# A mask as a penalty on ScalarE and TensorE, and two VectorE streams taken in turns

**Profile.** How to read it: one execution, slowest core, us unless ns; L and a number is a source line. 1 busy time by engine, 2 the same in 40 slices (tenths; PEclk the granted TensorE clock), 3 DMA queues, 4 the chain that set the end, 5 groups by cost and what they waited for, 6 DMA issues and landing times.

```text
span 5406.1 us, 66079 instructions
## 1 busy us (share of the span) xinstructions
PE 3769.9 (70%) x16088; PEld 2291.1 (42%) x16088; DVE 3567.8 (66%) x12821; ACT 2953.1 (55%) x7782; POOL 3838.0 (71%) x3654
## 2 busy tenths in 40 slices
PE   5345555668778867777788867777788846667766
PEld 2123333334445434445445534435445534444545
DVE  5687768877887687767777688767777745512211
ACT  4357545665565565575574565575575534434443
POOL 0377777777757677777777577777777777777773
PEclk6566666669879869868878868868879967878766
DMA  5244334342333343342343343342342222222220
GB/s 124 69 119 124 96 93 111 102 117 77 99 90 76 93 120 89 90 119 71 87 116 78 86 119 93 84 119 78 82 113 69 66 57 64 65 57 68 57 52 24
DMA packets 219537, 474.61 MB, mean 88 GB/s; under 512 B 76996, under 2 KB 89988, under 8 KB 218116
## 3 DMA queue, kind: packets, MB, share of 16 engines
q0 software_dynamic: 116736, 239.31, 17.4%
q1 hardware_dynamic: 102422, 231.08, 15.9%
HBM read 450.06 MB, written 20.05 MB: 87 GB/s over the span
## 4 chain that ended last, share of the span: by engine, by line
DVE 27%; PE 22%; POOL 21%; issue 14%; ACT 13%; DMA 2%; DVEq 1%; SPq 0%; POOLq 0%; ACTq 0%
POOL rows L684 21%; ACT rows L835 7%; PE small L1574 4%; DVE arena L1057 4%; PE wide L1542 3%; PE acc L1472 3%; PE s_bank L1484 2%; PE small L1558 2%; DVE arena L1046 2%; DVE arena L1040 2%; DVE hot_f L1224 2%; PE wide L1551 2%; DVE e_ring L1067 2%; PE wide L1410 1%; DVE rows L1306 1%
## 5 line engine op out<-in xcount | busy, mean ns | idle before, releaser
L684 POOL DMA_INDIRECT rows<-in_tables,row_i x3648 | 3837.5, 1052 | 1492.7 <-issue 1489.0
L835 ACT ACTIVATE rows<-rows,weight 128x128 f32<-128x128 f32 x3648 | 1088.9, 390 | 326.4 <-DMA rows<-in_tables,row_i 325.8
L1484 PE MATMUL s_bank<-turned_parts,select 128*128 128x384 bf16 x1920 | 480.8, 365 | 341.2 <-ACT e_ring L779 339.2
L1457 PE MATMUL ysum<-arena,fold 128*64 128x384 f32 x768 | 462.9, 696 | 272.6 <-DVE arena L1040 269.1
L1574 PEld LDWEIGHTS small<-rows,ident 128*128 128x128 f32 x3648 | 615.6, 261 | 58.0 <-issue 56.0
L1574 PE MATMUL small<-rows,ident 128*128 128x128 f32 x3648 | 628.6, 345 | 14.9 <-DVE rows L1306 14.7
L1472 PE MATMUL acc<-e_ring,t_ring 128*128 128x384 f32 x1280 | 601.6, 555 | 12.5 <-issue 12.5
L1306 DVE TENSOR_TENSOR rows<-rows 128x1024 f32<-128x1024 f32 x228 | 278.3, 1220 | 491.5 <-ACT rows L835 491.3
L1542 PE MATMUL wide<-k_t,q_t 64*128 64x512 f32 (+3 forms) x960 | 456.0, 594 | 94.4 <-issue 78.3
L1551 PE MATMUL wide<-ident,prob 128*128 128x128 f32 x1440 | 287.5, 346 | 312.6 <-ACT prob L821 312.0
L1067 DVE SCALAR_TENSOR_TENSOR e_ring<-m_bank,e_ring 128x384 f32<-128x384 f32 x640 | 352.0, 550 | 226.5 <-ACT e_ring L779 101.5
(11 more groups left out here) (175 smaller groups left out, 5672.4 us busy)
## 6 DMA issues: line engine op xcount, KB each, us to landing
b_ring<-bc_rows SPq DMA_DIRECT2D x192, 384.0 KB
c_ring<-bc_rows SPq DMA_DIRECT2D x192, 384.0 KB
rows<-in_tables,row_i POOLq DMA_INDIRECT x3648
t_ring<-in_dense_tables SPq DMA_DIRECT2D x160, 256.0 KB
bc_rows<-bc_f SPq DMA_DIRECT2D x48, 384.0 KB
arena<-in_x SPq DMA_DIRECT2D x11, 1024.0 KB, 9.9
arena<-in_x SPq DMA_DIRECT2D x3, 896.0 KB, 12.9
out<-out_s SPq DMA_DIRECT2D x36, 32.0 KB
```

Of the source, the lines that this page charges most:

```text
L684: nc.gpsimd.indirect_dma_start(rows[:, i % SLOTS, j, :], None, tables, bass.IndirectOffsetOnAxis(ap=row_i[:, g % AHEAD, at:at + 1], axis=0 ...
L835: last = nc.scalar.mul(rows[:, at, j, :], rows[:, at, j, :], weight[:, g % AHEAD, h, j:j + 1])
L1457: nc.tensor.matmul(ysum[DIM:P, 0:CH], fold[:], cy_r[u % 2], start=(p == 0), stop=(p == PAIRS - 1)).then_inc(y_summed, 1)
L1484: mm = nc.tensor.matmul(s_bank[:, 0:CH], select[:, c, :], turned_parts[:, n % 2, d, i, :], start=(i == 0), stop=(i == 2))
```

**Starting point.**

| | before |
|---|---|
| time, median of 3 | 5410.67 us (5403.39 to 5416.29) |
| profiled execution, its time and span | 5407.95 us, 5406.1 us |
| busy TensorE, matmuls | 3769.9 us, 70% |
| busy VectorE | 3567.8 us, 66% |
| busy ScalarE | 2953.1 us, 55% |
| busy GpSimd | 3838.0 us, 71% |
| chain that ended last | DVE 27%, PE 22%, POOL 21%, issue 14%, ACT 13% |

**Reference program.**

```python
sim = jnp.einsum('pbnhd,pkhd->pbnhk', q, pk_keys)          # 2 sides x 8 heads x 64 keys
scores, idx = jax.lax.top_k(sim, 16)
score = scores[0][..., :, None] + scores[1][..., None, :]  # 16 x 16 pairs
final_scores, pk_idx = jax.lax.top_k(score, 16)
final_scores = softmax(final_scores)
k = jnp.einsum('bnhk,bnhkd->bnhd', final_scores, keys_table[ind])
v = jnp.einsum('bnhk,bnhkd->bnhd', final_scores, values_table[ind])
attn = softmax(causal(jnp.einsum('bihd,bjhd->bhij', q, k)))
out = jnp.einsum('bhij,bjhd->bhid', attn, v) @ Wo

# the scan, for every state n and channel d:  h[l] = lam[l] * h[l-1] + bu[l],  y = sum_n c * h
lam = exp(sigmoid(u @ W_lam.T + b_lam) * (-8 * softplus(A)))
bu = b * u * sqrt(1 - lam ** 2 + 1e-6)
```

**Change tried.** The mask is no longer a product on VectorE. ScalarE makes a penalty, relu(16384 x (16.5 - rank sum)), from `m_bank`, in bf16, and TensorE adds it to the scores in `s_bank` with a fourth matmul by the identity; the scores are kept with the other sign, and the exponential takes them with scale -1. The rank sums are spread one tick ahead of the scores, and the table matmul follows one tick behind them, not two. On VectorE the scan ticks and the ranking pieces of a period are generators that yield after an operation, and are taken in turns; a wait for a ranking operation stands ahead of the next ranking operation, with a scan operation between. The halving comes after both.

```diff
-E_SLOTS = 3
+E_SLOTS = 2
+R_SLOTS = 2
+FAR = 16384.0
...
-DENSE_LAG = 3
+DENSE_LAG = 2
+CHUNK_TICKS = len(DENSE_HEADS) * KEY_CHUNKS
 DENSE = []
-for _k in range(DENSE_TICKS):
-    DENSE += [_k] + [None] * DENSE_LAG * ((_k + 1) % (len(DENSE_HEADS) * KEY_CHUNKS) == 0)
+for _k in range(0, DENSE_TICKS, CHUNK_TICKS):
+    DENSE += [None, *range(_k, _k + CHUNK_TICKS)] + [None] * DENSE_LAG
...
# ScalarE, dense_tick
-                    nc.scalar.activation(e_ring[:, k % E_SLOTS, :], s_bank[:, 0:CH], ACT.Exp).then_inc(e_ready, 1)
+                    nc.scalar.activation(e_ring[:, k % E_SLOTS, :], s_bank[:, 0:CH], ACT.Exp, scale=-1.0
+                                         ).then_inc(e_ready, 1)
+                k = dense_at(x, -1)
+                if k is not None:
+                    act.wait_ge(m_ready, k + 1)
+                    ring_free(act, s_ready, k - R_SLOTS + 1)
+                    nc.scalar.activation(r_ring[:, k % R_SLOTS, :], m_bank[:, 0:CH], ACT.Relu, bias=far_cut,
+                                         scale=-FAR).then_inc(r_ready, 1)
...
# VectorE
-            def dense_tick(x):
-
-                k = dense_at(x, 1)
-                if k is not None:
-                    dve.wait_ge(e_ready, k + 1)
-                    dve.wait_ge(m_ready, k + 1)
-                    e = e_ring[:, k % E_SLOTS, :]
-                    nc.vector.scalar_tensor_tensor(e, m_bank[:, 0:CH], CUT, e, ALU.is_gt, ALU.mult
-                                                   ).then_inc(masked, 1)
...
             def after(ins):

                 ranked[0] += 1
+                mine = ranked[0]
                 ins.then_inc(rank_step, 1)
-                dve.wait_ge(rank_step, ranked[0])
+                yield
+                dve.wait_ge(rank_step, mine)
                 plain(dve)
...
             def rank(pieces):
                 for g, (what, k) in pieces:
-                    RANK_PIECES[what](g, k)
+                    yield from RANK_PIECES[what](g, k)
+                    yield
+
+            def in_turn(*parts):
+
+                parts = list(parts)
+                while parts:
+                    parts = [part for part in parts if next(part, done) is not done]
...
-                for i, (ticks, dense, pieces, chores) in enumerate(periods):
-                    scan_ticks(ticks)
-                    for _, x in dense[:1]:
-                        dense_tick(x)
+                for i, (ticks, _, pieces, chores) in enumerate(periods):
+                    in_turn(scan_ticks(ticks), rank(pieces))
                     gap(i)
-                    rank(pieces)
                     if attending and i in (0, 3):
                         row_max(tt, old[i // 3])
-                    for _, x in dense[1:]:
-                        dense_tick(x)
...
# TensorE, spread_scores and spread_ranks
-                done = dense_at(x, 2)
+                done = dense_at(x, 1)
...
-                    pe.wait_ge(masked, done + 1)
+                    pe.wait_ge(e_ready, done + 1)
...
                     for i in range(3):
-                        mm = nc.tensor.matmul(s_bank[:, 0:CH], select[:, c, :], turned_parts[:, n % 2, d, i, :],
-                                              start=(i == 0), stop=(i == 2))
-                    mm.then_inc(s_ready, 1)
+                        nc.tensor.matmul(s_bank[:, 0:CH], select[:, c, :], turned_parts[:, n % 2, d, i, :],
+                                         start=(i == 0), stop=False)
+                    pe.wait_ge(r_ready, k + 1)
+                    nc.tensor.matmul(s_bank[:, 0:CH], ident_b[:], r_ring[:, k % R_SLOTS, :], start=False, stop=True
+                                     ).then_inc(s_ready, 1)
...
-                k = dense_at(x, 0)
+                k = dense_at(x, -1)
...
-                    ring_free(pe, masked, k)
+                    ring_free(pe, r_ready, k)
```

More of the change, by code:

```diff
@@ L179, in make_plan @@
         if k < len(DENSE):
-            units = len(DENSE_HEADS) * KEY_CHUNKS + DENSE_LAG
+            units = 1 + CHUNK_TICKS + DENSE_LAG
             n = DENSE_FROM + k // units
@@ L347, in program @@
         mean_w, wout = mean_wout[0:DIM, :], mean_wout[DIM:P, :]
-        one_eps = sb("one_eps", [P, 1])
-        ln_eps = sb("ln_eps", [P, 1])
+        biases = sb("biases", [P, 3])
+        one_eps, ln_eps, far_cut = (biases[:, i:i + 1] for i in range(3))
         w_eff = sb("w_eff", [P, STRIDE, DIM])
@@ L442, in program @@
         e_ring = sb("e_ring", [P, E_SLOTS, CH])
+        r_ring = sb("r_ring", [P, R_SLOTS, CH], BF16)
         t_ring = sb("t_ring", [P, TABLE_SLOTS, TABLE_PART, ROW])
@@ L512, in program @@
         m_ready = sem("m_ready")
-        masked = sem("masked")
+        r_ready = sem("r_ready")
         summed = sem("summed")
@@ L755, in scan_tick @@
                 act.wait_ge(lam2_ready, u + 1)
-                nc.scalar.activation(z_r[u % 2], z_r[u % 2], ACT.Ln, bias=one_eps[:], scale=-1.0
+                nc.scalar.activation(z_r[u % 2], z_r[u % 2], ACT.Ln, bias=one_eps, scale=-1.0
                                      ).then_inc(z_log, 1)
@@ L928, in _ @@
             nc.vector.memset(upad[:, 0:TAPS - 1], 0.0)
-            nc.vector.memset(one_eps[:], 1.0 + DECAY_EPS)
-            nc.vector.memset(ln_eps[:], LN_EPS)
+            nc.vector.memset(one_eps, 1.0 + DECAY_EPS)
+            nc.vector.memset(ln_eps, LN_EPS)
+            nc.vector.memset(far_cut, FAR * CUT)
             dve.wait_ge(weights_in, 16 * len(loads))
@@ L1077, in scan_ticks @@
                     if what == "s":
-                        scan_tick(a)
+                        yield from scan_tick(a)
                     else:
                         gate_rows(a)
+                    yield
             def out_of_scan(n, part):
@@ L1117, in max_a @@
                     last = nc.vector.max(top_v[:, q, 0:8], sims[:, q, :])
-                after(last)
+                yield from after(last)
             def find_a(g, k):
@@ L1122, in find_a @@
                     by_side = [P, 2, len(DENSE_HEADS), KEYS]
-                    after(nc.vector.tensor_tensor(
+                    yield from after(nc.vector.tensor_tensor(
                         apart[:].rearrange("p d s k -> p s d k"),
+                        top_v[:].rearrange("p (s h) j -> p s h j", s=2)[:, :, last_two, 0:1].broadcast_to(by_side),
                         sims[:].rearrange("p (s h) k -> p s h k", s=2)[:, :, last_two, :],
-                        top_v[:].rearrange("p (s h) j -> p s h j", s=2)[:, :, last_two, 0:1].broadcast_to(by_side),
                         ALU.subtract))
@@ L1163, in pair_values @@
             def pair_values(g, k):
-                after(nc.vector.scalar_tensor_tensor(
+                yield from after(nc.vector.scalar_tensor_tensor(
                     idx1[:], top_i[:, HEADS:, :], float(KEYS),
                     head_base[:].unsqueeze(2).broadcast_to([P, HEADS, TOP]), ALU.mult, ALU.add))
-                after(pairs(cand[:], top_v[:, 0:HEADS, :], top_v[:, HEADS:, :]))
+                yield from after(pairs(cand[:], top_v[:, 0:HEADS, :], top_v[:, HEADS:, :]))
             def pair_rows(g, k):
-                after(pairs(cand_i, top_i[:, 0:HEADS, :], idx1[:]))
-                after(nc.vector.tensor_copy(
+                yield from after(pairs(cand_i, top_i[:, 0:HEADS, :], idx1[:]))
+                yield from after(nc.vector.tensor_copy(
                     cand_of[:], hot_f[:, 0:HEADS * CANDS].unsqueeze(2).broadcast_to([P, HEADS * CANDS, 2])))
@@ L1194, in shift @@
                         last = nc.vector.match_replace(cand[:, h, :], best[:, h, 8:16], cand[:, h, :], LOWEST)
-                after(last)
+                yield from after(last)
                 nc.vector.tensor_copy(best_of[:], best_at[:])
                 ring_free(dve, weight_ready, g)
-                after(nc.vector.tensor_copy(zmax[:], best[:, :, 0]))
+                yield from after(nc.vector.tensor_copy(zmax[:], best[:, :, 0]))
                 nc.vector.tensor_tensor(best[:], best[:], zmax[:].unsqueeze(2).broadcast_to([P, HEADS, TOP]),
@@ L1223, in add_up @@
                 for n, far in ((25, 25), (12, 12), (6, 6), (3, 3), (1, 1), (1, 2)):
-                    after(nc.vector.tensor_tensor(table[:, :, 0:n, :], table[:, :, 0:n, :],
+                    yield from after(nc.vector.tensor_tensor(table[:, :, 0:n, :], table[:, :, 0:n, :],
                                                   table[:, :, far:far + n, :], ALU.add))
@@ L1234, in counts @@
                 d = len(DENSE_HEADS)
-                after(nc.vector.tensor_scalar(flags[:], cand[:, last_two, :], LOWEST, None, ALU.is_equal))
+                yield from after(nc.vector.tensor_scalar(flags[:], cand[:, last_two, :], LOWEST, None, ALU.is_equal))
                 for a in range(5):
@@ L1240, in counts @@
                 nc.vector.tensor_tensor(taken[:, :, 5:8], two[:, :, :, 0], two[:, :, :, 1], ALU.add)
```

(32 more changed lines are left out.)

**After the run.** Slower: a run takes 1.6% more time than it did.

The kernel became slower: 5,501.31 us median (5,491.99 to 5,509.72) against 5,413.48 us beside it, a ratio of 1.0163 with a 95% interval of 1.0137 to 1.0190, or about 88 us; that lies above the stated range, which ended at 5,460 us. The profiled execution spans 5,490.2 us, 84.1 us more than before.

What follows compares the result with a forecast made beforehand. GpSimd's gathers were taken to set the end, with a floor near 5,235 us. About 40% of some 176 us real waiting was to go: 5,411 - 70 = 5,340 us, range 5,240 to 5,460 us.

Steps and rivals of the forecast that it cites:

- GpSimd sets the end, and only its real waiting can be won: GpSimd's 3,648 gathers of 1.052 us set the end; only waiting for row slots, about 176 us, can be won.
- real waiting: GpSimd's idle time waiting for a free row slot, about 176 us, without first-gather idle and 0.303 us behind each gather.
- Freeing VectorE of 352 us brings the slots back sooner, and 40% of the waiting, 70 us, goes: 640 maskings, 352 us, leave VectorE; row slots come back sooner and about 40% of GpSimd's waiting goes, 70 us.
- ScalarE, 55 to 61% busy, can take a pass of 0.49 us: ScalarE, 55 to 61% busy in the waiting stretches, gets 640 more passes of about 0.49 us, 314 us.
- The fourth matmul brings TensorE to its limit: Slower side: 640 matmuls of at most 0.365 us, 234 us, bring TensorE near its limit in the 83% stretches.
- the fullest stretch: 1500 to 1800 us, the waiting stretch where the prediction had TensorE 83% busy.
- The penalty pass stands behind TensorE's attention work: ScalarE's penalty pass waits for a rank matmul that stands behind TensorE's attention work; no separate size given.
- The later halving holds the row sums: Slower side: on VectorE the halving comes later in its period and holds the row sums; no separate size given.
- Covering the semaphore turn-arounds by taking turns helps: On VectorE a scan operation now covers a ranking operation's semaphore turn-around; no separate size given.
- the other side: The slower outcome: GpSimd's waiting grows by half, to 5,500 us; chance of slower 0.30.
- the three reasons given for it: TensorE near its limit with the fourth matmul, ScalarE standing behind it before scan work, later halving holding row sums.
- the two stretches: 1500 to 1800 and 3000 to 3300 us, holding 43 and 38 us of GpSimd's real waiting by the prediction.

**Why the prediction was wrong.**

The main cause: the 640 penalty passes that ScalarE got are what made the kernel slower. With them left out and all else kept, the rank matmul and the added matmul too, the kernel takes 1.0040 of the time before, where the changed kernel takes 1.0163; so the pass, with the waits that hang on it, accounts for about 67 of the 88 us. It takes 371 us of ScalarE and made it stand 209 us for the rank sums. The same ScalarE weighs the gathered rows, which comes first of the three steps (weigh, halve, sum) that free a row slot. In the tiles with dense heads the weighing started 19.3 us after a head's last gather, where it had been 14.9; from the weighing to the end of the sum it took 12.4 us, where it had taken 12.0. So GpSimd, whose gathers set the end, waited 236 us for slots where it had waited 176. That the pass costs the time is shown by taking it away, and then the delay ahead of the weighing (15.8 us) and the waiting (166 us) go back with it. How much of the 67 us is the pass's own time on ScalarE, and how much the places where ScalarE and TensorE wait for each other on its account, is open but for the wait for the rank sums (about 22 us, below).

Point by point:

- *GpSimd sets the end, and only its real waiting can be won.* Right as an account: 60 us more waiting and 24 us more in the gathers are the 84 us by which the span grew. Of the sums only one is off: the waiting from 1500 to 1800 us comes to 42 us and not 43. That a gather keeps its length was tacitly assumed, and was wrong by up to 16 ns in the mean.
- *Freeing VectorE of 352 us brings the slots back sooner, and 40% of the waiting, 70 us, goes.* This is the step that failed. With the mask left out wholly, neither pass nor matmul in its place, and the turns kept, the kernel was still not faster: ratio 1.0016 (1.0003 to 1.0028). Its waiting fell by only 25 us, 176 to 151, and its gathers grew by 38 us. Nor was the fall the mask's doing: with the turns alone and the mask left on VectorE the waiting was 153 us. Against that kernel (ratio 1.0066) leaving the mask out was worth 0.0050 of the time, some 27 us; leaving it out without the turns was not tried. VectorE was busy 77%, but it was not what the slots waited for: it began the halving 0.5 us after the weighing, in the mean, before the change, and relieved of the mask it stood ahead of the row maximum, mostly for TensorE's scores, 670 us and not 372. A busy share told where there was work, not whose work the slot loop waits for.
- *ScalarE, 55 to 61% busy, can take a pass of 0.49 us.* This is the other half of the same failed step. The pass was 0.58 us, 371 us and not 314. Worse, the room was not spare. ScalarE's idle time included 326 us in which it stood ready before the rows had landed; with the pass these fell to 180 us, and the weighing came later. The prediction put the cost of that at nothing.
- *The fourth matmul brings TensorE to its limit.* Sized nearly rightly (at most 0.365 us each; 0.371 measured, 237 us), but nearly free: with the pass gone, leaving the matmul out as well gave 0.0024 of the time, 13 us, hardly clear of noise. TensorE still stood 661 us ahead of the table matmuls, and its busy time in the fullest stretch fell, from 250 to 235 us of 300.
- *The penalty pass stands behind TensorE's attention work.* True, and worth about 22 us, if that difference is more than noise: with the rank matmul issued first the wait of 209 us vanished and the ratio was 1.0124 (1.0106 to 1.0142).
- *The later halving holds the row sums.* Not so that the time shows it: with the halving moved up behind the scan ticks the kernel took 1.0150 (1.0133 to 1.0167), not to be told from 1.0163. The waiting fell by 25 us, but the gathers took 27 us more.
- *Covering the semaphore turn-arounds by taking turns helps.* With the mask left on VectorE and only the turns taken, the waiting did fall, 176 to 153 us, but each gather took 1,065 ns and not 1,052, 48 us in all, and the kernel became 0.66% slower (0.48 to 0.84%). With the moved mask the two effects about cancel: 1.0177 without turns, 1.0163 with them.

The time named for the other side, 5,500 us, was met in good part by luck. It was to come from waiting that grows by half, 88 us; the waiting grew by 60, a third, and 24 us came from longer gathers, which the prediction did not have. Of the three reasons given for it only one held, ScalarE's wait for TensorE, and that with about 22 us; the pass's own load on ScalarE, the main cause, was not among them.

The pass is 89 ns longer than the exponential of the same shape, 580 against 491 ns; it differs in that it reads its bias from a tile, writes bf16 and takes another function. The Trainium skill, page "ScalarE: Activation LUTs", section "What ACT_TABLE_LOAD costs", says that each scalar operand read through a pointer adds about 93 ns to an activation. The two rows agree with that, though no run here changed the bias alone. The Trainium skill, page "Perfetto Trace Analysis", section "Optimizing Scalar/DVE Operations", says that moving work from VectorE to ScalarE may make sense if VectorE is saturated. Here it was busy 77% in the two stretches and often idle ahead of TensorE's scores, and the move cost 1.8% when done without the turns.

**What to carry to other kernels.**

Before an operation is moved from a busy engine to a less busy one, ask of each what it does with its idle time: an engine that waits for the very data that the bottleneck delivers is idle because it is early, and filling that time makes it late. Follow the loop of the resource that sets the end (here a row slot: gather, weigh, halve, sum), and price added work on every engine of that loop. Leaving the moved work out wholly, at any cost to the output, shows about the most that the move can bring. Here, with the turns, that was nothing against the kernel before, and some 27 us against the turns alone, where 70 had been forecast. Look also at where the waits of that resource stand: here not all along the dense stretches, but at one gather of a tile, behind a step that gathers nothing.

**What the runs showed of the hardware.**

The gathers on GpSimd got longer whenever VectorE took scan and ranking operations in turns, 1,058 to 1,068 ns in the mean in the kernels with turns against 1,052 ns in the two without (before, and with the mask moved alone): 24 to 58 us over 3,648 gathers, as large as the effects under study. The timelines of all eight kernels agree on when this happens: the gathers during which VectorE ran nothing (729 to 1,081 of 3,648) took 943 to 946 ns in the mean and never more than 962, and each of the 948 to 984 gathers longer than 1,000 ns lay beside an operation on VectorE. Which of VectorE's operations lengthen a gather was not tried.
